# Second attention: rotated half of Q and K by row-swapping transfers, and its tail matmuls regrouped

### Which function is being tuned?

```python
def rotate_half(x):
    x1, x2 = x[..., ::2], x[..., 1::2]
    return jnp.stack((-x2, x1), axis=-1).reshape(x.shape)
q = q * cos + rotate_half(q) * sin          # the same for k
k = jnp.concatenate([pm_k, k], axis=2)      # 4 persistent keys ahead of 1024
v = jnp.concatenate([pm_v, v], axis=2)
scores = jnp.einsum('bhid,bhjd->bhij', q, k) * scale
scores = jnp.where(j <= i + 4, scores, -inf)
out = jnp.einsum('bhij,bhjd->bhid', softmax(scores), v)
out = out.transpose(0, 2, 1, 3).reshape(b, n, heads * dim_head) @ w_out.T
```

### Which lines change?

- ScalarE copies the Q and K projections from PSUM to SBUF (`raw`); two transfers for each swap the odd and even rows into the sine buffer (`swapped`). VectorE's shuffles go; its cosine products read SBUF and move from blocks 1 and 2 to 8 and 12, its sine product for K from 6 to 10, and both sums to block 13.
- The four tail columns' mask product is joined with that of the last block (one of 136 columns). Their value product takes all 128 partitions, and both heads' tails come behind both heads' main products.
- The persistent values are no longer added by a matmul of 4 partitions in PSUM; GpSimd copies them into the value tile.
- A reciprocal moves from block 0 to 4 on ScalarE, the second half's normalisation and output product from blocks 1 and 3 to 5 and 6, and the stacking copies are spread over eight blocks, one in each.

```diff
...
-    SUMS_AT, NORM_AT, OUT_AT = 7, (9, 1), (11, 3)
-    STACKS_AT = {0: [(0, 0)], 1: [(0, 1)], 2: [(1, 1), (0, 2)], 3: [(1, 0)], 4: [(1, 2)], 5: [(0, 3)], 6: [(1, 3)]}
+    SUMS_AT, NORM_AT, OUT_AT = 7, (9, 5), (11, 6)
+    STACKS_AT = {0: [(0, 0)], 1: [(0, 1)], 2: [(0, 2)], 3: [(1, 1)], 4: [(1, 0)], 5: [(1, 2)], 6: [(0, 3)], 7: [(1, 3)]}
     STACK_NO = {piece: k + 1 for k, piece in enumerate(x for m in sorted(STACKS_AT) for x in STACKS_AT[m])}
-    SIN_AT, ROPE_AT = 6, (7, 13)
+    RAW_AT = {1: 0, 3: 1}
+    COS_AT, SIN_AT, ROPE_AT = {8: 0, 12: 1}, 10, 13
+    RECIP_AT = 4
...
-        idb, maskq, maskk = sb("ident_bf", [P, P], BF16), sb("mask_qk", [P, P], BF16), sb("mask_kq", [P, P], BF16)
+        idb, maskq, maskk = sb("ident_bf", [P, P], BF16), sb("mask_qk", [P, P], BF16), sb("mask_kq", [P, P + 2 * NPM], BF16)
...
+                for a, width in ((0, P), (P + NPM, NPM)):
+                    nc.gpsimd.affine_select(out=maskk[:, a:a + width], in_=maskk[:, a:a + width], compare_op=ALU.is_ge, fill=NEG,
+                                            base=0, pattern=[[1, width]], channel_multiplier=-1)
...
+                    nc.vector.memset(v[p][:, NI, :, :], 0.0)
...
+            def swapped(n, t):
+                sp.wait_ge(raw_done, n * 2 + t + 1)
+                for a in range(2):
+                    sp.dma_start(sh[t][a::2, :], t1[t][1 - a::2, :]).then_inc(swap_done[t], 16)
...
+                if raw is None:
+                    wait_if(pe, sa_free, count - 1)
+                else:
+                    pe.wait_ge(raw_done, raw)
...
             def proj_v(n, p):
-                s = sa_use()
+                s = sa_use(1 if isinstance(n, int) and n == 0 else None)
                 for t in range(NI):
                     last = nc.tensor.matmul(s[:, t * P:(t + 1) * P], hb[p][:, t * P:(t + 1) * P], w[p][:, 2, :],
-                                            start=True, stop=(t > 0))
-                    if t == 0:
-                        nc.tensor.matmul(s[:, 0:P], k["ident"][0:NPM, :],
-                                         pmv[:, bass.ds(n % NP1 * 2, 2), :].rearrange("q h x -> q (h x)"), start=False, stop=True)
...
-                if diag:
+                if diag and j != LAST_OF[c]:
                     cut = NPM if j == TC * c else 0
                     last = nc.tensor.matmul(s[:, 0:P - cut], idb[:], maskk[:, cut:P], start=False, stop=True)
                 if j == LAST_OF[c]:
                     at, keys = slice((c + 1) * CH - NPM, (c + 1) * CH), slice((j + 1) * P, (j + 2) * P)
-                    nc.tensor.matmul(s[:, n_q:n_q + NPM], kHH[p][h][:, keys], q1[p][h][:, at], start=True, stop=False)
+                    nc.tensor.matmul(s[:, n_q:n_q + NPM], kHH[p][h][:, keys], q1[p][h][:, at], start=False, stop=False)
                     nc.tensor.matmul(s[:, n_q:n_q + NPM], kL1[p][h][:, keys], q2[p][h][:, at], start=False, stop=False)
-                    last = nc.tensor.matmul(s[:, n_q:n_q + NPM], idb[:], maskk[:, 0:NPM], start=False, stop=True)
+                    last = nc.tensor.matmul(s[:, 0:n_q + NPM], idb[:], maskk[:], start=False, stop=True)
...
-            def pv(n, p, h, m, use):
+            def pv(n, p, m, uses):
                 c, j, qs = span(m)
-                pe.wait_ge(st_free, use + 1)
+                if m == 0:
+                    pe.wait_ge(vpm_done, n + 1)
                 if j == 0:
                     wait_if(pe, oT_done, n * 2 + c - 1)
                 n_q = qs.stop - qs.start
-                e_of = (esum[c] if j == 0 else e[RANK[m] % EB])[:, h, :]
+                e_of = esum[c] if j == 0 else e[RANK[m] % EB]
                 tail = j == LAST_OF[c]
-                last = nc.tensor.matmul(po[c][rows(h), qs], v[p][:, j, h, :], e_of[:, 0:n_q], start=(j == 0), stop=not tail,
-                                        skip_group_check=True)
+                for h in range(2):
+                    pe.wait_ge(st_free, uses[m, h] + 1)
+                    last = nc.tensor.matmul(po[c][rows(h), qs], v[p][:, j, h, :], e_of[:, h, 0:n_q], start=(j == 0), stop=not tail,
+                                            skip_group_check=True)
+                    if not tail:
+                        last.then_inc(pv_done, 1)
                 if tail:
-                    last = nc.tensor.matmul(po[c][rows(h), CH - NPM:CH], v[p][0:NPM, j + 1, h, :], e_of[0:NPM, n_q:n_q + NPM],
-                                            start=False, stop=True, skip_group_check=True)
-                last.then_inc(pv_done, 1)
+                    for h in range(2):
+                        nc.tensor.matmul(po[c][rows(h), CH - NPM:CH], v[p][:, j + 1, h, :], e_of[:, h, n_q:n_q + NPM],
+                                         start=False, stop=True, skip_group_check=True).then_inc(pv_done, 1)
...
+            def raw(n, t, use, r):
+                act.wait_ge(sa_full, use + 1)
+                wait_if(act, rope_done, (n - 1) * 2 + t + 1)
+                nc.scalar.activation(t1[t][:], sa[r][:], ACT.Copy).then_inc(raw_done, 1)
...
-            def rotate(n, t):
-                s, use = full()
-                nc.vector.tensor_tensor(t1[t][:], s[:], rope[:, 0, :], ALU.mult)
-                nc.vector.stream_shuffle(sh[t][:], s[:], swap).then_inc(sa_free, 1)
-                return use
-            def sine_k(n, use):
-                dve.wait_ge(sa_free, use + 1)
+                return sa[r], sav.next()[0]
+            def cosine(n, t):
+                dve.wait_ge(swap_done[t], n * 32 + 32)
+                nc.vector.tensor_tensor(t1[t][:], t1[t][:], rope[:, 0, :], ALU.mult).then_inc(cos_done, 1)
+            def sine_k(n):
+                dve.wait_ge(swap_done[1], n * 32 + 32)
                 nc.vector.tensor_tensor(sh[1][:], sh[1][:], rope[:, 1, :], ALU.mult).then_inc(sin_k_done, 1)
...
                     if ahead is not None and m in QK_AT:
-                        k_use = rotate(ahead, QK_AT[m])
+                        sar.next()
                     if ahead is not None and m == SIN_AT:
-                        sine_k(ahead, k_use)
-                    if ahead is not None and m in ROPE_AT:
-                        roped(ahead, ROPE_AT.index(m))
+                        sine_k(ahead)
+                    if ahead is not None and m in COS_AT:
+                        cosine(ahead, COS_AT[m])
+                    if ahead is not None and m == ROPE_AT:
+                        for t in range(2):
+                            roped(ahead, t)
...
             def sine_q(n):
-                use, _ = sar.next()
                 wait_if(pool, kl_done, n * 2)
-                pool.wait_ge(sa_free, use + 1)
+                pool.wait_ge(swap_done[0], n * 32 + 32)
...
+            def pm_values(n, p):
+                pool.wait_ge(sin_done, n + 1)
+                pool.wait_ge(sa_free, sav.count())
+                nc.gpsimd.tensor_copy(v[p][0:NPM, 0, :, :], pmv[:, bass.ds(n % NP1 * 2, 2), :]).then_inc(vpm_done, 1)
```

More of the change, by code:

```diff
@@ L779, in turn, with count @@
             self.i = None
+    def count(self):
+        return self.c if self.i is None or isinstance(self.i, int) else (self.i - 1) * self.per + self.c
     def next(self):
-        c = self.c
+        use, r = self.count(), self.c % 2
         self.c += 1
-        return (c if self.i is None or isinstance(self.i, int) else (self.i - 1) * self.per + c), c % 2
+        return use, r
 def attention1(nc, d, k, hT, x_tok):
@@ L833, in attention1 @@
     TURN_AT, LAST_MAX_AT = (10, 13), 12
-    SUMS_AT, NORM_AT, OUT_AT = 7, (9, 1), (11, 3)
-    STACKS_AT = {0: [(0, 0)], 1: [(0, 1)], 2: [(1, 1), (0, 2)], 3: [(1, 0)], 4: [(1, 2)], 5: [(0, 3)], 6: [(1, 3)]}
+    SUMS_AT, NORM_AT, OUT_AT = 7, (9, 5), (11, 6)
+    STACKS_AT = {0: [(0, 0)], 1: [(0, 1)], 2: [(0, 2)], 3: [(1, 1)], 4: [(1, 0)], 5: [(1, 2)], 6: [(0, 3)], 7: [(1, 3)]}
     STACK_NO = {piece: k + 1 for k, piece in enumerate(x for m in sorted(STACKS_AT) for x in STACKS_AT[m])}
-    SIN_AT, ROPE_AT = 6, (7, 13)
+    RAW_AT = {1: 0, 3: 1}
+    COS_AT, SIN_AT, ROPE_AT = {8: 0, 12: 1}, 10, 13
+    RECIP_AT = 4
     SA_USES = 2 * (1 + 2 + 2 * len(USES) + 2)
+    SAV_USES = SA_USES - 4
     ST_USES = 2 * (2 * NB + 2 + 2)
@@ L880, in attention1 @@
         ln_done, rec_done, oT_done, pm_done = sem("ln_done"), sem("rec_done"), sem("oT_done"), sem("pm_done")
-        max_done = sem("max_done")
-        sin_k_done = sem("sin_k_done")
+        vpm_done = sem("vpm_done")
+        sin_k_done, raw_done, cos_done = sem("sin_k_done"), sem("raw_done"), sem("cos_done")
+        swap_done = [sem("swap_done0"), sem("swap_done1")]
         with nc.Block() as prep:
@@ L907, in _ @@
                                         pattern=[[-1, P]], channel_multiplier=1)
-                nc.gpsimd.affine_select(out=maskk[:], in_=maskk[:], compare_op=ALU.is_ge, fill=NEG, base=0,
-                                        pattern=[[1, P]], channel_multiplier=-1)
+                for a, width in ((0, P), (P + NPM, NPM)):
```

(104 more changed lines are left out.)

### What did one profiled run look like?

How to read it: one execution, slowest core, us unless ns; L and a number is a source line. 1 busy time by engine, 2 the same in 40 slices (tenths; PEclk the granted TensorE clock), 3 DMA queues, 4 the chain that set the end, 5 groups by cost and what they waited for, 6 DMA issues and landing times. The chain is left out here.

```text
span 2936.8 us, 46802 instructions
## 1 busy us (share of the span) xinstructions
PE 2639.7 (90%) x14848; PEld 1491.7 (51%) x14848; DVE 2151.1 (73%) x3562; ACT 1624.3 (55%) x2716; POOL 403.0 (14%) x511
## 2 busy tenths in 40 slices
PE   4888888888668499999999999999999969999998
PEld 2111111112555255555555555555555538888888
DVE  6999999997685788888888888888888742222232
ACT  2899999998222144554455545445544534444443
POOL 0000000000332221222122112212211100000000
PEclk7899999999789789999999999999999989999999
DMA  5311111100000100000000000000000010000000
GB/s 159 88 33 33 32 26 22 32 16 2 8 6 3 42 21 21 19 11 20 20 10 20 20 20 10 20 20 10 20 20 20 1 65 4 4 5 5 5 4 8
DMA packets 37991, 66.48 MB, mean 23 GB/s; under 512 B 4957, under 2 KB 22502, under 8 KB 37386
## 3 DMA queue, kind: packets, MB, share of 16 engines
q1 hardware_dynamic: 37898, 65.24, 7.9%
HBM read 37.70 MB, written 10.49 MB: 16 GB/s over the span
## 5 line engine op out<-in xcount | busy, mean ns | idle before, releaser
L357 DVE TENSOR_REDUCE s_neg_max<-s_scores 128x1 f32<-128x1024 f32 x512 | 598.1, 1214 | 37.7 <-PE s_scores L298 30.5
L382 ACT ACTIVATE s_exps<-s_scores,s_neg_max 128x1024 f32<-128x1024 f32 x512 | 568.3, 1112 | 59.7 <-DVE s_neg_max L357 56.4
L1190 ACT ACTIVATE s_exps<-s_scoresT 128x512 f32<-128x512 f32 (+3 forms) x640 | 279.8, 468 | 291.1 <-PE s_scoresT L1079 132.6
L1278 DVE TENSOR_REDUCE s_max<-s_scores 128x1 f32<-128x132 f32 (+7 forms) x512 | 369.9, 752 | 67.9 <-PE s_scores L1049 63.1
L298 PE MATMUL s_scores<-s_q_stack,s_k_stack 96*128 96x512 bf16 x1024 | 315.2, 395 | 85.3 <-ACT s_exps L382 50.0
L1318 DVE TENSOR_TENSOR s_exp_sum<-s_exp_sum,s_exps 128x1024 f32<-128x1024 f32 (+4 forms) x384 | 345.3, 899 | 14.6 <-PE s_outT L1096 7.9
L1075 PE MATMUL s_scoresT<-s_q,s_kHH 128*128 128x512 f32 (+3 forms) x768 | 330.7, 431 | 2.7 <-ACT s_exps L1190 1.6
L1563 ACT ACTIVATE s_hT<-s_ps_h,s_b 128x512 f32<-128x512 f32 x288 | 192.7, 688 | 221.8 <-PE s_ps_h L1496 221.1
L312 PE MATMUL s_post_acc<-s_exps,s_v_scaled 128*32 128x512 f32 x2048 | 277.2, 615 | 22.5 <-ACT post L372 21.8
L1650 DVE SCALAR_TENSOR_TENSOR s_acc<-s_ps_o,s_gates,s_acc 128x128 f32<-128x128 f32 x256 | 72.1, 344 | 301.1 <-PE s_ps_o L1509 301.1
L1096 PE MATMUL s_outT<-s_exps,s_v 128*64 128x512 f32 (+3 forms) x1280 | 284.2, 489 | 0.0
(11 more groups left out here) (196 smaller groups left out, 4048.4 us busy)
## 6 DMA issues: line engine op xcount, KB each, us to landing
s_h_batch<-hT SPq DMA_DIRECT2D x32, 512.0 KB, 3.3
s_q_stack<-q_parts SPq DMA_DIRECT2D x48, 192.0 KB
s_k_stack<-k_parts SPq DMA_DIRECT2D x48, 192.0 KB
s_w<-qkv_wT SPq DMA_DIRECT2D x32, 192.0 KB, 2.3
k_parts<-s_qk_parts SPq DMA_DIRECT2D x40, 128.0 KB, 2.4
q_parts<-s_qk_parts SPq DMA_DIRECT2D x24, 128.0 KB, 2.4
s_w<-w1T SPq DMA_DIRECT2D x1, 2304.0 KB, 9.0
s_w<-w2T SPq DMA_DIRECT2D x1, 2304.0 KB
```

The costliest lines, as they stand in the source:

```text
L357: nc.vector.tensor_reduce(nm[:, u % RING, h:h + 1], ps[n % RING][:], AX, ALU.max, negate=True).then_inc(max_ready, 1)
L382: nc.scalar.activation(e[:, u % RING, h, :], ps[n % RING][:], ACT.Exp, bias=nm[:, u % RING, h:h + 1], accum_out=den[:, u % RING, h:h + 1]) ...
L1190: nc.scalar.activation(out[:, 0:n_q], stp[r][:, 0:n_q], ACT.Exp, scale=SCALE).then_inc(st_free, 1)
L1278: last = nc.vector.tensor_reduce(dst, src, AX, ALU.max)
```

### How long did it take before?

| | |
|---|---|
| median of 3 runs | 2941.35 us (2934.17 to 2941.8) |
| profiled execution, its own time | 2938.65 us |
| its span | 2936.8 us |
| granted TensorE clock, mean | 0.957 |
| TensorE busy | 2639.7 us (90%) |
| VectorE busy | 2151.1 us (73%) |
| ScalarE busy | 1624.3 us (55%) |
| GpSimd busy | 403.0 us (14%) |

### Faster or slower?

New time over old: 1.0031, so close to no change.

| | before | after |
|---|---|---|
| median of 20 runs each | 2937.24 us | 2948.03 us |
| range of the runs | 2927.63 to 2943.74 | 2938.49 to 2952.64 |
| ratio after / before | | 1.0031 (95%: 1.0022 to 1.0039) |
| profiled execution, its own time | 2938.65 us | 2938.49 us |
| its span | 2936.8 us | 2936.1 us |

The changed kernel is slower by about 9 us by the ratio, 0.3% (the medians are 10.8 us apart), although TensorE is busy for 87 us less. (The profiled execution of the changed kernel was its fastest of 20, so the two spans say nothing of the difference.)

The account below looks back on a forecast made before the run. TensorE was taken as the bound. Savings of 1.1 us a pair against a wait of about 0.4 were put at net 0.8 us, times 32 pairs about 26 us: 2915 us, range 2890 to 2939.

Parts of the forecast that it names:

- What bounds the layer: Changed layer: TensorE bounds it, busy for 397 of 400 us, so the time follows what leaves its stream.
- What leaves TensorE's stream: Per pair of heads, products and waits that go from TensorE's stream: together 1.1 us saved.
- the persistent values' product: TensorE's product that adds the persistent values: 0.41 us a pair to the next row's start, goes whole.
- four masks: Four mask products of four columns on TensorE go; 0.7 us busy together, overlapping neighbours, taken as 0.3 us a pair.
- the shuffle's wait: TensorE's output product waits 0.33 us a pair for a VectorE shuffle; this wait goes.
- the tails: Tails' value products on TensorE keep their number; 0.1 us a pair for saved switches to 4 partitions.
- The wait for a buffer at the last maxima scores: VectorE's work moved into blocks 8 to 13 makes the next maxima scores wait about 0.4 us a pair.
- the output product's wait: TensorE's 0.33 us wait goes, as the output product comes later, into a buffer that ScalarE frees.
- The way to the other side that was named: VectorE 2 us or more behind in last blocks delays ScalarE's first stacking copy; 1.5 us a pair, about 2954 us; slower 0.10.

### Why was the prediction wrong?

The prediction said 2915 us, faster by 26 us; the kernel took 2948.03, slower by 0.3%. (Its own terms, 1.1 us a pair saved and 0.4 lost, give 0.7 us a pair and 22 us, not the 0.8 and 26 it went on with.)

**What bounds the layer: right at first, then no longer.** It took TensorE as the bound, busy for 397 of 400 us. After the change TensorE is busy for 374 of 400 and waits for VectorE at three places of each pair of heads. A shorter stream counts only up to the first engine that has to be waited for, and the prediction's sum had just one such place.

**What leaves TensorE's stream: right in kind, too small in size.** It gave 1.1 us a pair: 0.41 for the persistent values' product, 0.3 for four masks, 0.33 for the shuffle's wait, 0.1 for the tails. The first three measured 0.39, 0.32 and 0.33. (The persistent values' product took 0.60 from the stream, but 0.2 came back, as the sum behind it now waits for VectorE's last add; with VectorE's products early the stretch took 1.98 us, against 2.58 before.) The tails' value products were the term mis-sized: 1.42 us, not 0.1. With the tails alone changed, the old kernel went from a pair of 42.61 us to 41.75, ratio 0.9920. The prediction's reason, saved switches to 4 partitions, is at most a part of it. Before, the order was main product and tail of one head, then of the other, and the two heads' main products began 0.57 us apart; now the two main products stand next to each other, and in the trace they begin within 0.01 us of each other, as the two tails do. One head's main and tail product of the last block took 0.57 us from start to start before (0.37 and 0.20), and both heads' together take 0.44 (0.27 and 0.17) after. An estimate from these rows: a second main and a second tail, one behind the other at these lengths, cost 0.27 and 0.17 us, which is 0.44 of the 0.70 us saved in each half. The other 0.26 may be the switch. The Trainium skill, TensorEngine Tiling (Array Packing), section "Key Properties", says that a change of tiling mode drains TensorE. No run here shows whether products of 4 partitions between products of 128 are such a change, since order and partitions always changed together.

**The wait for a buffer at the last maxima scores: right, and too small.** It gave 0.4 us, from four VectorE operations of 1.22 us moved into the last six blocks, and 0.79 came. With three of them taken out again (Q's cosine in block 2, K's sine in 7, K's cosine in 8), this wait went to zero and the kernel took 2925.32 us.

**The failed step: that the output product's wait simply goes.** The prediction booked 0.33 us as saved, "as that product now comes later, into a buffer that ScalarE frees". That looked at the product's buffer and not at its input. The input is the normalisation on VectorE, which had moved from block 1 to block 5, behind a queue of adds and maxima. There TensorE waits for 1.24 us a pair, some 40 us over 32 pairs. This is the main cause of the measured outcome: with GpSimd's product started a little later, which takes this wait away, the changed kernel took 2911.32 us and was faster than the old one by 0.8%.

**And what makes the normalisation late: GpSimd.** The stacking copies were spread over more blocks, so that K's second copy comes a block later; GpSimd's difference and its sine product behind it come 2 us and 2.3 us later in the pair. VectorE's adds come 2.7 us earlier: the shuffles and cosine products no longer stand ahead of them, and TensorE has its output product behind this place (which of these moves did it was not tested). The sine product of 2.5 us now begins just ahead of an 8-column add of two SBUF tiles on VectorE, which then takes 2.2 us instead of 0.17. The add ends within 0.02 us of the GpSimd product. With that product cut to 4 columns the kernel took 2908.17 us; with it whole but started after the add, 2911.32 us, ratio 0.9918 to the kernel before (0.9887 to 0.9950), against 1.0031 for the change as it was. The collision was visible before the change too: adds of 776 columns had a mean of 1428 ns where they take 962 undisturbed, but TensorE did not wait for them. The Trainium skill, SBUF — State Buffer, "Who interferes with whom" and the summary of rules behind it, states this: a VectorE instruction with two SBUF inputs contends with a GpSimd instruction that reads SBUF, and the one that is issued second waits until the first has finished; with at most one SBUF input, outside the modes that use two ports, it does not contend. The trace agrees with the first half, as the add ended 0.02 us behind the product, and with the second, as maxima and normalisations that read PSUM kept their 0.96 and 0.68 us beside the same GpSimd product.

**The way to the other side that was named** (late rotated sums holding up ScalarE, 2954 us) was near in size and is not what happened: no wait for ScalarE appears among TensorE's waits after.

**Where the tails' gain went.** Half of it was never to be had: after the last maxima scores TensorE had no slack over VectorE's 1.4 us of maxima (it idled for 0.02 us there before the change), and products shortened by 0.71 us there only lengthened the wait for the maxima (0.73 us, also with the tails alone). The other half went into the wait for the normalisation. With the tails put back as they were and the rest of the change kept, the kernel took 2941.29 us, no more than with them.

**Two errors that partly cancelled.** The tails gave 1.32 us a pair more than the prediction had for them, and two waits that it had at nothing (1.24 and 0.71) and one that it had 0.39 too small took 2.34 more. That the kernel came out only 0.3% slower is luck as far as the prediction goes.

Left open: whether the whole change pays with both the GpSimd product held back and VectorE's products early. Each alone gave 0.9918 and 0.9948; the two together were not run. Why the 0.18 us in block 4 went was not traced. Open too are what part of the tails' 1.42 us is the order of the two heads and what part the 4 partitions, and why the granted clock fell in two pairs of the changed kernel's trace, and in no such pair of the old one's.

### What carries over to other kernels?

When a consumer moves to a new place in its engine's order, list what it reads, what else uses the tile that its producer frees, and what stands ahead of that producer; a buffer that comes free earlier is worth nothing if the input comes later. On VectorE, price an operation with two SBUF inputs by what GpSimd runs at that moment: compare means of the same shape and look for one that ends together with a GpSimd row. And before counting a saving on the busiest engine, look at the next point where it meets another engine, with the slack there: 1.7 us of shorter matmuls a pair gained 0.86 us in one order and 0.09 in another.

### What did the runs show of the hardware?

- A VectorE add of two SBUF tiles waited for the end of a GpSimd product: 8 columns in 2.2 us against 0.17. It also works the other way: the GpSimd difference that began during an add took 2.77 us instead of 2.36.
- VectorE's reductions and products with an input in PSUM were not slowed by the same GpSimd product.
- The last value products of one half, in the order main, tail, main, tail over two heads and with tails on 4 partitions, took 1.14 us; in the order main, main, tail, tail with all on 128 partitions they took 0.44. In the second order the two heads' products began within 0.01 us of each other. Order and partitions were not changed apart.
- The granted clock fell from 1.00 to 0.50 (1.2 GHz) for some 3 us in two of 18 pairs after the change. The values' projection, which ran there, took 3.60 us in place of 2.19.
- Transfers of 256 KB between partitions in SBUF landed in 2.3 us (median of 128), and TensorE's matmuls of 512 columns kept their mean (463 and 462 ns).
